# Token sort of an expert-routed kernel: one-hot of the low bits in 16 operations, the extra slots' rows as three more columns, slot 0's statistics and normalisation moved ahead

### What is the reference?

```python
# x (4, 512, 512) float32, token_ids (4, 512), ctx (4, 512, 512): one 512x512 matrix per expert
def _L0_xattn_ref(h, token_ids, Wg, Wu, Wd):        # Wg = Wu = Wd = ctx
    tid = clip(token_ids, 0, 25000 - 1)
    expert_ids = minimum(tid // 6250, 3)
    for e in range(4):
        g = silu(einsum('bsd,fd->bsf', h, Wg[e]))
        u = einsum('bsd,fd->bsf', h, Wu[e])
        y = einsum('bsf,df->bsd', g * u, Wd[e])
        out = where((expert_ids == e)[..., None], y, out)
    return out

x = x + _L0_xattn_ref(_layernorm(x), token_ids, ctx, ctx, ctx)
x = x + _L0_ffn_ref(_layernorm(x), ...)   # gated FFN, int8 activations, ternary weights
```

### Which lines change?

VectorE's one-hot of the low bits is made by 16 operations of 128x128 float16 each, with a float32 scalar per partition, in place of one of 128x2048 from float32; each has its own semaphore count, and TensorE's 16 matmuls wait for them one by one. The product of the high bits' one-hot with the token position goes to GpSimd. The high bits' one-hot has 19 columns instead of 16, the first three with the tile numbers of the extra slots, so that the inverting matmuls give the rows of all 19 slots and one copy makes the indices. The rank takes fewer dependent steps, and constants are cast while TensorE works. TensorE's transposes of group 5 wait for the indices' copy. slot_stats(0) moves ahead of scales(0) on VectorE, and slot_xn(0) ahead of group_hi(0) on ScalarE.

```diff
@@ -141,22 +141,24 @@
...
-        starts = start(4)
-        pg = start(NX * CPP).rearrange("p (b c) -> p b c", b=NX)
+        starts = start(E)[:, 1:]
+        start0 = Wf[:, at[0] - E:at[0]]
+        starts_i = start(4, I32)
+        pg = start((E + 1) * CPP).rearrange("p (b c) -> p b c", b=E + 1)
...
-        hi_f = start(CPP * NT).rearrange("p (c h) -> p c h", c=CPP)
-        hi_tok = start(CPP * NT, F16).rearrange("p (c h) -> p c h", c=CPP)
+        hi_f = start(CPP * NS).rearrange("p (c h) -> p c h", c=CPP)
+        hi_tok = start(CPP * NS, F16).rearrange("p (c h) -> p c h", c=CPP)
+        iota_16 = start(P, F16)
+        lo_f = start(CPP)
...
@@ -493,6 +497,10 @@
                     pool.wait_ge(of_a_ok, i + 1)
                     nc.gpsimd.tensor_tensor(to[:, :], to[:, :], of_b, ALU.add).then_inc(slot_scales_ok, 1)
 
+            pool.wait_ge(hi_ok, 1)
+            nc.gpsimd.tensor_tensor(hi_tok, hi_f, tpos.unsqueeze(2).to_broadcast([P, CPP, NS]),
+                                    ALU.mult).then_inc(hi_tok_ok, 1)
+
             pool.wait_ge(idx_ok, 1)
             for s in range(3):
                 gather(s)
...
@@ -684,10 +692,10 @@
             norms(1)
             norms(2, slice(0, KC // 2))
             norms(2, slice(KC // 2, KC))
+            slot_xn(0)
             group_hi(0)
             group_hi(1)
             group_hi(2)
-            slot_xn(0)
             group_hi(3)
             slot_xh(0)
             group_hi(4)
...
@@ -845,7 +853,7 @@
                 if CT_BANK[g] == 6 and g < FIRST_ROUND:
                     pe.wait_ge(cross_read, 1)
                 if CT_BANK[g] == 7 and g < FIRST_ROUND:
-                    pe.wait_ge(inv_read, 1)
+                    pe.wait_ge(idx_ok, 1)
                 if g == 15:
 
                     pe.wait_ge(h_ok, 2)
...
@@ -867,9 +875,10 @@
             for g in range(FIRST_ROUND - 1):
                 transpose_group(g)
 
-            pe.wait_ge(hot_ok, 1)
+            pe.wait_ge(hi_tok_ok, 1)
             for c in range(CPP):
-                done_by = nc.tensor.matmul(inv_ps[:, 0:NT], lo_hot[:, c, :], hi_tok[:, c, :],
+                pe.wait_ge(hot_ok, c + 1)
+                done_by = nc.tensor.matmul(inv_ps[:, 0:NS], lo_hot[:, c, :], hi_tok[:, c, :],
                                         start=(c == 0), stop=(c == CPP - 1))
             done_by.then_inc(inv_ok, 1)
 
...
@@ -1147,59 +1156,70 @@
             for s in scan:
                 nc.vector.memset(s[:, :, 0:PAD], 0.0).then_inc(consts_f, 1)
             nc.vector.memset(rowtot, 0.0).then_inc(consts_f, 1)
-            dve.wait_ge(consts, 11)
-            for a, b in ((tpos, tpos_i), (iota_p, iota_i), (row, row_i), (tile0, tile0_i)):
-                nc.vector.tensor_copy(a, b).then_inc(consts_f, 1)
-            dve.wait_ge(consts_f, 7)
+            nc.vector.memset(start0[:, 0:1], 0.0).then_inc(consts_f, 1)
+            nc.vector.memset(pg[:, E, :], 0.0).then_inc(consts_f, 1)
+            dve.wait_ge(consts_f, 5)
 
             dve.wait_ge(tok_in, 16)
             for b in range(NX):
                 nc.vector.tensor_scalar(scan[0][:, b, PAD:], tok, float((b + 1) * PER_EXPERT), None,
                                         ALU.is_ge).then_inc(chain, 1)
-            for b in range(NX):
-                nc.vector.tensor_scalar(ge[:, b, :], tok, float((b + 1) * PER_EXPERT), None,
-                                        ALU.is_ge).then_inc(chain, 1)
-            done[0] += 2 * NX
+            done[0] += NX
             dve.wait_ge(chain, done[0])
 
             src, dst, step = scan[0], scan[1], 1
             while step < CPP:
-                link(nc.vector.tensor_tensor(dst[:, :, PAD:], src[:, :, PAD:],
-                                             src[:, :, PAD - step:PAD + CPP - step], ALU.add))
+                nc.vector.tensor_tensor(dst[:, :, PAD:], src[:, :, PAD:],
+                                        src[:, :, PAD - step:PAD + CPP - step], ALU.add).then_inc(chain, 1)
+                done[0] += 1
+                if step == 1:
+                    for b in range(NX):
+                        nc.vector.tensor_scalar(ge[:, b, :], tok, float((b + 1) * PER_EXPERT), None,
+                                                ALU.is_ge).then_inc(chain, 1)
+                    done[0] += NX
+                dve.wait_ge(chain, done[0])
                 src, dst, step = dst, src, 2 * step
             nc.vector.tensor_copy(rowtot[:, 0:NX], src[:, :, PAD + CPP - 1]).then_inc(rowtot_ok, 1)
+
+            dve.wait_ge(consts, 11)
+            for a, b in ((pg[:, 0, :], tpos_i), (tpos, tpos_i), (iota_16, iota_i), (hx[:, NX:], iota_i[:, 0:NT]),
+                         (row, row_i), (tile0, tile0_i)):
+                nc.vector.tensor_copy(a, b).then_inc(consts_f, 1)
+            dve.wait_ge(consts_f, 11)
             dve.wait_ge(cross_ok, 1)
             nc.vector.tensor_copy(cross, sort_ps[:, 0:8]).then_inc(cross_read, 1)
             dve.wait_ge(cross_read, 1)
 
+            nc.vector.tensor_tensor(pg[:, 1:E, :], src[:, :, PAD - 1:PAD + CPP - 1], bc(cross[:, 0:NX], CPP),
+                                    ALU.add).then_inc(chain, 1)
             nc.vector.tensor_scalar(starts[:, 0:NX], cross[:, 4:4 + NX], -1.0, float(T), ALU.mult, ALU.add).then_inc(chain, 1)
-
-            nc.vector.tensor_tensor(pg, src[:, :, PAD - 1:PAD + CPP - 1], bc(cross[:, 0:NX], CPP), ALU.add).then_inc(chain, 1)
+            nc.vector.tensor_scalar(starts_i[:, 0:NX], cross[:, 4:4 + NX], -1.0, float(T), ALU.mult, ALU.add).then_inc(chain, 1)
+            done[0] += 3
+            dve.wait_ge(chain, done[0])
+
+            nc.vector.tensor_tensor(val, pg[:, 0:E, :], pg[:, 1:E + 1, :], ALU.subtract).then_inc(chain, 1)
+            nc.vector.tensor_scalar(tau_f[:, 0:NX], starts_i[:, 0:NX], 7, None, ALU.logical_shift_right).then_inc(chain, 1)
             done[0] += 2
             dve.wait_ge(chain, done[0])
-
-            nc.vector.tensor_copy(val[:, 0, :], tpos).then_inc(chain, 1)
-            nc.vector.tensor_tensor(val[:, 1:, :], pg, bc(starts[:, 0:NX], CPP), ALU.add).then_inc(chain, 1)
+            nc.vector.tensor_tensor(val, val, bc(start0, CPP), ALU.add).then_inc(chain, 1)
+            nc.vector.tensor_copy(hx[:, 0:NX], tau_f[:, 0:NX]).then_inc(chain, 1)
             done[0] += 2
             dve.wait_ge(chain, done[0])
-            link(nc.vector.tensor_tensor(val[:, 0:NX, :], val[:, 0:NX, :], pg, ALU.subtract))
             link(nc.vector.tensor_tensor(dlt, val[:, 1:, :], val[:, 0:NX, :], ALU.subtract))
-            link(nc.vector.tensor_tensor(dlt, dlt, ge, ALU.mult))
-            link(nc.vector.tensor_tensor(rank, val[:, 0, :], dlt[:, 0, :], ALU.add))
-            link(nc.vector.tensor_tensor(rank, rank, dlt[:, 1, :], ALU.add))
-            link(nc.vector.tensor_tensor(rank_i, rank, dlt[:, 2, :], ALU.add))
-            nc.vector.tensor_scalar(lo_i, rank_i, P - 1, None, ALU.bitwise_and).then_inc(chain, 1)
+            link(nc.vector.tensor_tensor(val[:, 1:, :], dlt, ge, ALU.mult))
+            link(nc.vector.tensor_tensor(dlt[:, 0:2, :], val[:, 0:2, :], val[:, 2:, :], ALU.add))
+            link(nc.vector.tensor_tensor(rank_i, dlt[:, 0, :], dlt[:, 1, :], ALU.add))
+            nc.vector.tensor_scalar(lo_i, rank_i, P - 1, None, ALU.bitwise_and).then_inc(lo_ok, 1)
             nc.vector.tensor_scalar(hi_i, rank_i, 7, None, ALU.logical_shift_right).then_inc(chain, 1)
-            done[0] += 2
+            done[0] += 1
             dve.wait_ge(chain, done[0])
-
-            nc.vector.tensor_tensor(hi_f, iota_h.unsqueeze(1).to_broadcast([P, CPP, NT]), bc(hi_i, NT),
-                                    ALU.is_equal).then_inc(chain, 1)
-            nc.vector.tensor_tensor(lo_hot, iota_p.unsqueeze(1).to_broadcast([P, CPP, P]), bc(lo_i, P),
-                                    ALU.is_equal).then_inc(chain, 1)
-            done[0] += 2
-            dve.wait_ge(chain, done[0])
-            nc.vector.tensor_tensor(hi_tok, hi_f, bc(tpos, NT), ALU.mult).then_inc(hot_ok, 1)
+            dve.wait_ge(lo_ok, 1)
+
+            nc.vector.tensor_tensor(hi_f, hx.unsqueeze(1).to_broadcast([P, CPP, NS]), bc(hi_i, NS),
+                                    ALU.is_equal).then_inc(hi_ok, 1)
+            link(nc.vector.tensor_copy(lo_f, lo_i))
+            for c in range(CPP):
+                nc.vector.tensor_scalar(lo_hot[:, c, :], iota_16, col(lo_f, c), None, ALU.is_equal).then_inc(hot_ok, 1)
 
             nc.vector.tensor_tensor(gt, tile0.unsqueeze(1).to_broadcast([P, NX, NT + 1]), bc(starts[:, 0:NX], NT + 1),
                                     ALU.is_gt).then_inc(chain, 1)
...
@@ -1210,16 +1230,8 @@
             done[0] += 3
             dve.wait_ge(chain, done[0])
 
-            link(nc.vector.tensor_tensor(hot, gt[:, :, 1:], gt[:, :, 0:NT], ALU.subtract))
             dve.wait_ge(inv_ok, 1)
-            nc.vector.tensor_copy(inv_f, inv_ps[:, 0:NT]).then_inc(inv_read, 1)
-            dve.wait_ge(inv_read, 1)
```

(25 more changed lines are left out.)

### What does the profiler show before the change?

One profiled execution on the slowest core, in us unless ns is written; L12 is line 12 of the kernel. 1 busy time (PEld: TensorE's weight loads), 2 busy tenths in 40 slices (PEclk: granted clock), 3 DMA queues, 4 the chain that ended last, 5 costly groups with the idle time before them and its releaser, 6 DMA issues.

```text
span 326.7 us, 5627 instructions
## 1 busy us (share of the span) xinstructions
PE 302.2 (93%) x1505; PEld 151.3 (46%) x1505; DVE 245.0 (75%) x565; ACT 215.0 (66%) x305; POOL 231.0 (71%) x298
## 2 busy tenths in 40 slices
PE   1889889999999999969789999999999999999993
PEld 1645645554555555534334444444444444444451
DVE  5789677657874666844877889889898898986591
ACT  3677678768666744414687777887769877787530
POOL 2255675237687678933787798999888999898554
PEclk9999999999999999999999999999999999999999
DMA  6989689007898397750044144443353523444303
GB/s 211 336 303 388 211 303 393 17 0 130 257 224 227 66 123 200 114 97 18 0 81 80 37 94 103 82 107 85 79 113 65 114 73 90 102 80 109 83 15 131
DMA packets 75615, 43.64 MB, mean 134 GB/s; under 512 B 66048, under 2 KB 66048, under 8 KB 75456
## 3 DMA queue, kind: packets, MB, share of 16 engines
q1 hardware_dynamic: 72784, 34.09, 43.8%
q0 software_dynamic: 2800, 9.18, 8.0%
HBM read 22.81 MB, written 4.19 MB: 83 GB/s over the span
## 4 chain that ended last, share of the span: by engine, by line
PE 67%; DVE 8%; POOL 7%; issue 6%; DMA 5%; ACT 4%; SPq 1%; POOLq 0%; DVEq 0%; ACTq 0%
PE psum L1027 28%; PE psum L934 22%; PE psum L1045 13%; DMA STAGE<-experts_dram 3%; PE psum L913 2%; POOL STAGE L583 2%; DVE CT L1228 2%; ACT CT L628 2%; PE psum L927 2%; POOL STAGE L542 1%; DMA CT<-STAGE 1%; POOL w_tern L589 1%; POOL out_dram L569 1%; DMA STAGE<-STAGE 1%; ACT CT L653 1%
## 5 line engine op out<-in xcount | busy, mean ns | idle before, releaser
L1027 PE MATMUL psum<-WT,STAGE 128*128 128x512 bf16 x512 | 120.0, 379 | 4.5 <-DMA STAGE<-STAGE 2.6
L542 POOL TENSOR_TENSOR STAGE<-STAGE 128x512 f32<-128x512 f32 x64 | 81.2, 1270 | 26.2 <-DVE STAGE L1435 25.6
L1027 PEld LDWEIGHTS psum<-WT,STAGE 128*128 128x128 bf16 x512 | 49.9, 98 | 65.4 <-DVE STAGE L1435 2.9
L1045 PE MATMUL psum<-WT,CT 128*128 128x512 bf16 x256 | 64.4, 379 | 1.0 <-DMA CT<-STAGE 1.0
L1435 DVE SCALAR_TENSOR_TENSOR STAGE<-psum,sx,STAGE 128x512 f32<-128x512 f32 x64 | 47.8, 748 | 16.0 <-PE psum L1027 7.8
L934 PE MATMUL psum<-CT,xT 128*128 x228 | 52.3, 379 | 2.8 <-DVE CT L1228 1.9
L742 ACT ACTIVATE STAGE<-psum,sx 128x512 f32<-128x512 f32 x64 | 43.2, 676 | 17.4 <-PE psum L1027 17.2
L934 PE MATMUL psum<-CT,hT 128*128 x228 | 52.3, 379 | 0.6 <-issue 0.6
L761 ACT ACTIVATE STAGE<-STAGE,sh 128x2048 int16<-128x2048 f32 x15 | 30.0, 2002 | 25.8 <-DVE sh L1499 25.8
L1045 PEld LDWEIGHTS psum<-WT,CT 128*128 128x128 bf16 x256 | 24.8, 98 | 31.5 <-DMA CT<-STAGE 1.9
L1442 DVE TENSOR_REDUCE sh<-STAGE 128x1 f32<-128x1024 f32 x31 | 37.4, 1207 | 0.9 <-POOL STAGE L542 0.9
(11 more groups left out here) (164 smaller groups left out, 418.2 us busy)
## 6 DMA issues: line engine op xcount, KB each, us to landing
STAGE<-w_gate_dram SPq DMA_DIRECT2D x8, 512.0 KB, 9.3
STAGE<-w_up_dram SPq DMA_DIRECT2D x8, 512.0 KB, 9.2
STAGE<-w_down_dram SPq DMA_DIRECT2D x8, 512.0 KB, 5.2
STAGE<-experts_dram SPq DMA_DIRECT2D x3, 1024.0 KB, 8.4
STAGE<-experts_dram SPq DMA_DIRECT2D x2, 512.0 KB, 9.6
STAGE<-ln_weight_dram SPq DMA_DIRECT2D x1, 1024.0 KB, 5.8
X<-x_dram,idx POOLq DMA_INDIRECT x16, 5.8
STAGE<-STAGE SPq DMA_TRANSPOSE x16, 2.4
```

The source lines that it names most:

```text
L542: nc.gpsimd.tensor_tensor(hw[par][:, c * D:(c + 1) * D], h[:, c * D:(c + 1) * D], lnw[:, c * D:(c + 1) * D], ALU.mult).then_inc(hw_ok, 1)
L1027: done_by = nc.tensor.matmul(ps[pair(n)].rearrange("p (c i) -> p c i", i=P), qxT[par][:, k, :], block_w[:, k, :, :], start=(k == 0), stop= ...
L1045: done_by = nc.tensor.matmul(d_ps[par].rearrange("p (c i) -> p c i", i=P), qT[par][:, k, :], rows_w[:, k, :, :], start=(k == 0), stop=(k = ...
```

### What were the times without the change?

| | us |
|---|---|
| median of 3 runs | 329.44 |
| lowest, highest | 328.84, 330.28 |
| the profiled execution, its own time | 328.51 |
| its span in the trace | 326.7 |
| busy: TensorE matmuls | 302.2 |
| busy: VectorE | 245.0 |
| busy: GpSimd | 231.0 |
| busy: ScalarE | 215.0 |

### Did it help?

The edit cost 0.8% of the run time.

The changed kernel took 332.15 us (median of 5 runs, 331.59 to 333.12) against 329.44 us before (5 runs, 328.84 to 330.28): ratio 1.008, 95% interval 1.0049 to 1.0111. It is slower. Timed again on another occasion, with 12 runs against 17 of the kernel before, it took 331.47 us against 330.30: ratio 1.0048, interval 1.0026 to 1.0070. The profiled execution took 331.59 us, with a span of 329.9 us in place of 326.7.

What follows compares the result with a forecast made beforehand. Two paths were taken to meet: the sort ending in slot 0's gathers, and expert loads and norms ending in the scale. With 0.9 us gained off the path and 0.8 lost on it, the forecast was 330.2 us, range 328.7 to 331.5.

Steps and rivals of the forecast that it cites:

- The new sort does not start the inverting matmuls sooner, as TensorE transposes until then: In the token sort: operands come early, but the inverting matmuls still start at 11.2 us, as TensorE is busy transposing.
- Gathers start 0.9 us sooner, and slot 0's rows come at 16.1 us instead of 17.0: At the sort's tail: one copy replaces five operations, leaving some 0.6 us of 1.5 between inverting matmuls and first gather.
- The norms, not the sort, end last: Where the two paths meet: the experts' norms reach VectorE at 14.66 us as before, so the sort does not end last.
- Statistics and normalisation in front delay the scale to 18.5, the high conversion to 19.0 and the low half to 19.6: On VectorE and ScalarE: statistics take 1.05 us after a possible 0.4 us wait; low half at 19.6 instead of 18.2.
- Of a delay of 0.7 to 1.4 us, 0.8 reaches the end: Behind slot 1's statistics: they and what hangs on them move 0.7 to 1.4 us, of which 0.8 lengthens the kernel.
- The strongest other way: the rows land by 15 us in an idle gap: On VectorE: slot 0's first product starts 0.9 us sooner, giving 328.5 us; faster by over 0.5% had chance 0.16.
- the forecast's own sum: Whole kernel: 0.9 us of sorting gained off the path, 0.8 us lost on it, giving 330.2 us.

### Why was the prediction wrong?

The forecast was 330.2 us, in a range of 328.7 to 331.5, most likely without a difference; measured were 332.15 us against 329.44, a clear loss, and 331.47 against 330.30 when timed again.

**The main cause.** Slot 0's statistics now stand ahead of the experts' scale on VectorE, and slot 0's normalisation ahead of the first high conversion on ScalarE, while the gathered rows land later than VectorE could start the scale. With only these two moves on the old kernel the time rose by a ratio of 1.0053 (1.0030 to 1.0077), and the fastest run from 328.47 to 330.46 us; with only the new sort it rose by 1.0011 (0.9979 to 1.0042), which these runs cannot tell from no change. In the changed kernel the first low half of the experts' conversion starts at 20.03 us instead of 18.20, and slot 3's first product at 47.28 instead of 45.46.

The 1.83 us, from rows: the old kernel began the maximum of the norms at 15.72 us. In the changed kernel VectorE stands waiting for slot 0's rows until 16.37, 0.65 us past that point, and the statistics then hold it for 1.02 us, to 17.39. Together the scale is 1.67 us late. (The norms came 0.15 us later in this execution, at 14.81 for 14.66, but that is not what counted: when the changed kernel was timed again they came at 14.67, the rows at 16.35 and the low half still started at 20.00.) ScalarE started converting 0.61 us after the scale's last operation started, in place of 0.19 (16.99 to 17.18), as the normalisation ran until then: 0.42 us. That makes 2.08 us with rounding at the high conversion; the low half, which before stood behind the statistics for 1.02 us and now only waits 0.77 us for its high half, gets 0.25 back.

Point by point:

- *The new sort does not start the inverting matmuls sooner, as TensorE transposes until then.* Right: 11.21 us against 11.22. The operands did not come early, though, as the forecast had put it: the last of the sixteen operations ended at 10.99 us, where the old sort's last operand had been ready at 10.79. TensorE's transposes, which ran until 11.2 us, hid that.
- *Gathers start 0.9 us sooner, and slot 0's rows come at 16.1 us instead of 17.0.* The direction was right, the size too large. From the end of the inverting matmuls to the first gather had been put at 0.6 us and was 0.99, of which 0.52 passed before the one copy started and 0.47 from its start to the gather. That is 0.48 us less than before, not 0.9. The rows came by 16.37; before, the first load that waits for them went out at 16.84, so they were there 0.5 us sooner. With the old sort and the two moves they were there at 16.44, so hardly any of this is sure to be the sort's.
- *The norms, not the sort, end last.* Right in the old order, where the time did not move clear of noise with the new sort alone. In the new order it no longer held: the norms were ready for the maximum at about 15.84 us, and VectorE waited for the sort's rows until 16.37. The forecast had allowed 0.4 us for this wait; it was 0.5.
- *Statistics and normalisation in front delay the scale to 18.5, the high conversion to 19.0 and the low half to 19.6.* The mechanism was right and each size a little small: about 18.8, 19.26 and 20.03. The whole was 1.83 us where 1.4 had been put; 0.27 us of the difference is that the rows came at 16.37 and not at 16.1.
- *Of a delay of 0.7 to 1.4 us, 0.8 reaches the end.* This is the step that failed. The stretch behind had been called a serial chain, and yet a part of the delay was struck off with no row that showed slack. Slot 3's first product was late by 1.82 us out of 1.83. With the statistics' move alone, in an execution without other disturbances, the delay was 1.34 us at the low half, 1.39 at slot 3, 1.38 at 317 us and 1.4 in the span. The delay is carried in full.
- *The strongest other way: the rows land by 15 us in an idle gap.* They came at 16.37. A gap of 0.95 us did open in VectorE ahead of 14.81, but the rows were 1.6 us too late for it.

This step does not explain the whole of the first timing. With 1.8 us in place of 0.8 the forecast's own sum would have given 331.3 us, still inside its range; what carried the measured 332.15 beyond it is another 0.9 us, and the cause of that is open.

**What stays open.** The first timing gave 2.7 us, of which the moves explain 1.8. The profiled executions of the changed kernel, both times, and of the kernel with the new sort alone had three waits of some 1.0 us together late in the second layer. Between 172 and 319 us the first of them lost 1.29 us on the kernel before and the new sort alone 1.24, while the kernel with only the statistics moved, which has the new sort too, lost nothing. The profiled executions of the three other kernels with one or both moves, and of the kernel before, had none of these waits. Where the kernel before scatters, from 328.42 to 331.55 us, its runs at 329.6 to 329.9 would fit such waits, but its only trace is of a run of 328.5 us. Of the 17 executions of the changed kernel only one (330.23 us) came within 2.7 us of the fastest of before, 328.42. Whether the new sort makes the waits more frequent was not settled; timed alone its interval reaches up to 1.4 us. The 2.7 us rest on five runs and the 1.2 us between the medians of the second timing on twelve, and the intervals of their ratios overlap.

### What carries over to other kernels?

Before an operation is moved ahead of another in an engine's queue, compare when its input lands with when the operation behind it would become ready: the later input now holds both. Here an input that landed at 16.4 us was put ahead of work that was ready at 15.8, and the queue lost the wait and the operation's own 1.0 us. A delay at the head of a serial stretch is to be counted in full until a row shows idle time that would absorb it, and a saving on a branch that ends early counts nothing until another operation is made to use it.

### What did the runs show of the hardware?

**Sixteen short operations took longer than one long one.** The one-hot of the low bits took 2.28 us as a single operation of 2048 columns from float32 and 3.16 us as sixteen float16 operations of 128 columns, about 0.2 us from start to start. The two also differ in kind and type, so the count was not tried by itself. The Trainium skill, "VectorE: DVE Perf Modes", section on the TRN2 errata, says that VectorE's operations on SBUF run slower than specified "by a fixed cost per instruction, not by a constant factor"; the trace agrees in direction. By that section's table, 58 cycles plus a quarter of the 128 columns at 0.96 GHz, an estimate for all sixteen would be 1.5 us. The section adds that the measured fixed term is about 150 cycles, and with it the estimate is 3.0 us; the trace, with 3.16, is near the second. Here the longer time showed no cost, as TensorE was busy until 11.2 us either way.

**TensorE's clock fell by half in some executions, with waits that left it alone in others.** With the two moves on the old kernel, TensorE idled in the profiled execution for 1.97 us ahead of 15.44, and the granted clock was at half from about 16.5 us to 23.3. It fell while the engine was at work again, before the wait of 1.14 us ahead of 18.93, which is the one for the scale; and the wait ahead of 15.44 comes before the moves have any effect. The windows view of that execution: stretch, its length, TensorE's busy time and count, granted clock, DMA share, GB/s.

```profile
14.00:17.00 3.00, 1.56 (x7) 0.92 0.67 203
17.00:24.00 7.00, 5.86 (x19) 0.55 0.93 310
24.00:30.00 6.00, 5.41 (x36) 1.00 1.05 392
```

And its timeline of TensorE in that stretch:

```profile
15.44 0.49 PE L889 MATMUL psum<-WT,ones_f 128*128 128x128 f32 x2 [1.97 <-DVE WT L1145]
15.76 2.02 PE L880 MATMUL psum<-WT 128*128 128x512 f16 x6
...
18.93 1.12 PE L864 MATMUL psum<-ident,STAGE 128*128 128x128 f32 x4 [1.14 <-DVE scales L1128]
...
19.83 4.06 PE L880 MATMUL psum<-WT 128*128 128x512 f16 x10
```

Ten filler matmuls (products that only keep TensorE busy) took 4.06 us here and 2.33 us in the changed kernel, where the granted clock stayed at 1.00 in spite of a longer wait for the scale, 1.72 us. Slot 0's first product started at 25.10 us rather than 23.52, and slot 3's at 48.87 rather than 47.28, and as the low halves were only 0.06 us apart, this fall cost about 1.5 us. The Trainium skill, "TensorE: Matmul & The Clock Gate", Part 1, names two levels, 1.2 and 2.4 GHz; the trace agrees, with 0.43 us from start to start of 512 columns at a granted clock of 0.50 and 0.21 at 1.00. With the normalisation moved alone TensorE idled for 1.64 us ahead of 21.82 and 0.90 ahead of 23.35, the clock was 0.76 from 24 to 30 us, and slot 3's first product started 3.93 us late where the low half had been 2.72 late. The moves are not needed for it: with the new sort alone the clock was 0.81 from 144 to 153 us, behind a wait of 2.70 us, and 0.81 with the two moves alone, behind 2.62 us. The other five profiles have the same wait there, of 2.61 to 2.70 us, and show 1.00.
